# The order of two groups' chunks in the last passes of a four-layer graph network

## The edit

Group 0 below is the last group, group 1 the one before it. Only places in the table and one count of unread matmuls change. On VectorE `residual1` and `stats_y` of group 0 come ahead of `stats` 1 of group 1 (`normalise_y` and `turn_y` stay behind it). On ScalarE `normalise_y` and `turn_y` of group 0 come ahead of `normalise` 1 of group 1, and `product_q` of group 0 ahead of `turn_c` of group 1. On TensorE `turn_y` and `product_q` of group 0 (in the last group with the values, what `product_v` does elsewhere) come ahead of `turn_c` 1 of group 1. On GpSimd `stats_y` of group 0 comes ahead of `stats` 1 of group 1. The 18 unread matmuls ahead of `turn_c` 1 of group 1 are gone; the four ahead of `turn_y` 1 of group 0 stay.

```diff
-    ("mix1", 0, 0, (20, 0, 22, 11)), ("residual1", 0, 0, (0, 0, 25, 0)), ("turn_y", 1, 0, (22, 26, 28, 0)),
-    ("stats_y", 0, 0, (0, 0, 26, 13)), ("product_q", 0, 0, (23, 28, 0, 14)), ("product_k", 0, 0, (24, 29, 0, 0)),
-    ("normalise_y", 0, 0, (0, 25, 27, 0)), ("product_v", 0, 0, (11, 13, 0, 0)), ("scores", 0, 0, (27, 0, 0, 0)),
+    ("mix1", 0, 0, (20, 0, 22, 11)), ("residual1", 0, 0, (0, 0, 23, 0)), ("turn_y", 1, 0, (21, 25, 28, 0)),
+    ("stats_y", 0, 0, (0, 0, 24, 12)), ("product_q", 0, 0, (22, 27, 0, 14)), ("product_k", 0, 0, (24, 29, 0, 0)),
+    ("normalise_y", 0, 0, (0, 24, 27, 0)), ("product_v", 0, 0, (11, 13, 0, 0)), ("scores", 0, 0, (27, 0, 0, 0)),
...
-    ("stats", 0, 1, (0, 0, 19, 10)), ("residual2", 0, 1, (0, 0, 21, 0)), ("stats", 1, 1, (0, 0, 23, 12)),
-    ("turn_c", 1, 1, (21, 27, 30, 0)), ("normalise", 1, 1, (0, 24, 13, 0)), ("products_s", 0, 1, (0, 0, 29, 0)),
+    ("stats", 0, 1, (0, 0, 19, 10)), ("residual2", 0, 1, (0, 0, 21, 0)), ("stats", 1, 1, (0, 0, 26, 13)),
+    ("turn_c", 1, 1, (23, 28, 30, 0)), ("normalise", 1, 1, (0, 26, 13, 0)), ("products_s", 0, 1, (0, 0, 29, 0)),
...
-    ("elu", 0, 1, (0, 37, 36, 15)), ("stats", 2, 1, (0, 0, 38, 16)), ("normalise", 2, 1, (0, 39, 24, 0)),
+    ("elu", 0, 1, (0, 37, 36, 15)), ("stats", 2, 1, (0, 0, 38, 16)), ("normalise", 2, 1, (0, 39, 25, 0)),
...
             def turn_c(g, n):
                 c = third(g)
                 if n == 1:
-                    spin_last(g, 18, 0)
+                    spin_last(g, 0, 0)
                     spin_end(g, 42)
```

## The program it belongs to

```python
def reference(x, adj, ...):
    x = _layernorm(x + _L0_gnn_ref(x, adj, adj, ...))      # three gated steps (z, r, tanh)
    x = _layernorm(x + _L1_gnn_ref(x, adj, Wq, Wk, Wv))    # rel = adj.T * (q k^T), each row over its norm, times v
    x = _layernorm(x + _L2_gnn_ref(x, w_qkv, ...))         # 8 heads, masked softmax; o @ w_proj; o + ln(o)
    x = _layernorm(x + _L3_gnn_ref(x, W, a, beta, adj))    # masked softmax of s1 + s2; elu(att @ h + beta * h)
    return x

def _L1_gnn_ref(...):
    rel = adjacency.T[None] * jnp.einsum('bnd,bmd->bnm', q, k)
    rel = rel / jnp.linalg.norm(rel, axis=2, keepdims=True)
    return jnp.einsum('bnm,bmd->bnd', rel, v)
```

## Where the time went without the edit

| | |
|---|---|
| time, median of 3 | 1471.54 us |
| profiled execution, its own time | 1471.26 us |
| its span, first to last instruction | 1469.3 us |
| mean granted TensorE clock | 0.996 |
| busy: TensorE, weight loads | 97%, 83% |
| busy: VectorE, ScalarE, GpSimd | 76%, 61%, 26% |
| chain that ended last: TensorE, VectorE, ScalarE | 85%, 9%, 3% |

### One profiled run, no edit

How to read it: one execution, slowest core, us unless ns; L and a number is a source line. 1 busy time by engine, 2 the same in 40 slices (tenths; PEclk the granted TensorE clock), 3 DMA queues, 4 the chain that set the end, 5 groups by cost and what they waited for, 6 DMA issues and landing times.

```text
span 1469.3 us, 30607 instructions
## 1 busy us (share of the span) xinstructions
PE 1422.8 (97%) x11758; PEld 1222.7 (83%) x11758; DVE 1115.3 (76%) x2702; ACT 902.1 (61%) x1640; POOL 382.3 (26%) x367
## 2 busy tenths in 40 slices
PE   7999999999999999999999999999999999999986
PEld 6778788888888888888888888888888888888764
DVE  4555678878787877878788787877878787787876
ACT  4555566666666666666666666666666656666442
POOL 4111221403132141313314131230423124042212
PEclk9999999999999999999999999999999999999998
DMA  5000000001000000100000010000001000000000
GB/s 170 1 29 1 30 2 16 30 1 44 1 14 29 14 29 0 43 0 14 29 14 29 0 43 0 14 29 14 29 0 43 0 14 29 4 24 0 15 1 29
DMA packets 29339, 30.43 MB, mean 21 GB/s; under 512 B 1808, under 2 KB 28176, under 8 KB 29296
## 3 DMA queue, kind: packets, MB, share of 16 engines
q1 hardware_dynamic: 28672, 29.43, 6.1%
q0 software_dynamic: 624, 0.40, 0.1%
HBM read 21.44 MB, written 8.39 MB: 20 GB/s over the span
## 4 chain that ended last, share of the span: by engine, by line
PE 85%; DVE 9%; ACT 3%; issue 2%; POOL 0%; DMA 0%; DVEq 0%; SPq 0%; ACTq 0%; POOLq 0%
PE psA L572 45%; PE psB L572 9%; PE psB L587 6%; PE psC L587 5%; PE psA L634 4%; PE psA L686 3%; PE psB L764 2%; PE psB L696 2%; PE psB L826 2%; PE psC L896 2%; DVE h_tok L1234 1%; ACT vbd L1070 1%; PE psB L749 1%; DVE al L1199 1%; PE psC L696 1%
## 5 line engine op out<-in xcount | busy, mean ns | idle before, releaser
L438 POOL TENSOR_TENSOR hl<-tr,hh 128x512 fp32r<-128x512 f32 x96 | 122.5, 1296 | 423.9 <-ACT hh L981 423.9
L969 ACT COPY tz<-psA 128x512 f32<-128x512 f32 x96 | 56.3, 587 | 123.1 <-PE psA L572 123.1
L1204 DVE SCALAR_TENSOR_TENSOR tr<-tr,h 128x512 f32<-128x512 f32 x96 | 76.3, 805 | 56.4 <-ACT tr L977 56.3
L977 ACT ACTIVATE tr<-psA,bias_r 128x512 f32<-128x512 f32 x96 | 66.0, 688 | 71.0 <-PE psA L572 71.0
L1199 DVE TENSOR_TENSOR al<-psA,ah 128x512 fp32r<-128x512 f32 x96 | 62.1, 685 | 57.6 <-ACT ah L964 57.6
L992 ACT ACTIVATE th<-psA,bias_h 128x512 f32<-128x512 f32 x96 | 66.0, 688 | 58.0 <-PE psA L572 57.5
L1191 DVE TENSOR_TENSOR hl<-h,hh 128x512 fp32r<-128x512 f32 x96 | 63.3, 687 | 43.5 <-ACT hh L959 42.0
L1210 DVE TENSOR_TENSOR tz<-psA,tz 128x512 f32<-128x512 f32 x96 | 66.2, 690 | 32.4 <-PE psA L572 32.4
L450 POOL TENSOR_TENSOR ln_rsA<-ln_veA,minus_half 128x4 f32<-128x4 f32 x16 | 20.0, 1248 | 251.5 <-DVE ln_nmA L1252 251.5
L572 PE MATMUL psA<-hh,u3h 128*128 128x512 f32 x192 | 80.0, 417 | 5.5 <-DVE al L1199 5.5
L1216 DVE TENSOR_TENSOR th<-th,h 128x512 f32<-128x512 f32 x96 | 66.6, 693 | 20.3 <-ACT th L992 20.3
(11 more groups left out here) (286 smaller groups left out, 4551.1 us busy)
## 6 DMA issues: line engine op xcount, KB each, us to landing
x_in<-in_x_dram SPq DMA_DIRECT2D x16, 512.0 KB, 4.0
x_res<-in_x_dram SPq DMA_DIRECT2D x16, 512.0 KB, 3.4
out_dram<-y SPq DMA_DIRECT2D x15, 512.0 KB, 3.1
probs<-in_L_gnn_w_w_dram SPq DMA_DIRECT2D x2, 512.0 KB, 5.8
y<-in_L_gnn_w_qkv_dram SPq DMA_DIRECT2D x2, 384.0 KB, 10.7
probsT<-in_L_gnn_u_w_dram SPq DMA_DIRECT2D x2, 256.0 KB, 6.7
probsT<-in_L_gnn_w_w_dram SPq DMA_DIRECT2D x1, 512.0 KB, 8.4
out_dram<-tr SPq DMA_DIRECT2D x1, 512.0 KB, 2.9
```

The costliest lines, as they stand in the source:

```text
L438: nc.gpsimd.tensor_tensor(rhl[:, f, :], rh[:, f, :], rhh[:, f, :].bitcast(F32), ALU.subtract).then_inc(rhl_ready.s, 1)
L969: nc.scalar.copy(tz[:, f, :], psA[:, f, :]).then_inc(u_copied.s, 1)
L977: nc.scalar.activation(tr[:, f, :], psA[:, f, :], ACT.Tanh, bias=bias_r[:, f:f + 1], scale=0.5).then_inc(tr_ready.s, 1)
L1204: nc.vector.scalar_tensor_tensor(out=rh[:, f, :], in0=tr[:, f, :], scalar=1.0, in1=h[:, f, :], op0=ALU.add, op1=ALU.mult).then_inc(rh_read ...
```

## Expected

Small steps of VectorE, GpSimd and ScalarE were taken to end nearly all TensorE waits in the last passes; 0.9 us (late copy, net) plus 2.3 us (clock) gave +3.2 us, 1474.7 us, range 1471.4 to 1477.8.

## Measured

Run time stayed within half a per cent, up by 0.20%.

The kernel with the change takes 1474.54 us (median of 14 runs, 1471.57 to 1475.34) and the kernel before 1471.91 us (14 runs beside them, 1470.84 to 1472.68): ratio 1.0020, 95% interval 1.0013 to 1.0027. It is slower by 2.6 us. In a later series of runs the same two took 1475.08 us (12 runs) and 1471.44 us (23 runs), ratio 1.0022, interval 1.0012 to 1.0033.

A forecast was written before the change was run, and what follows sets the result against it.

The forecast's parts named there:

- What bounds: Last passes: nearly all waits for TensorE end on small steps of VectorE, GpSimd or ScalarE.
- The gain: VectorE's residual of the last group: moved statistics stood over a wait for rnorm; 1.1 us freed, q products 0.6 earlier.
- The 0.5 us that the moved statistics were to take back: Moved statistics stand ahead of VectorE's odd tiles of the last group, losing about 0.5 us of the 1.1 freed.
- The late copy: Other group's turned tokens, copied behind four vbd copies: spread_s at 1412.1 for 1411.16, logits and softmax 0.9 us later.
- The clock: TensorE empty an estimated 5.7 us; clock falls, q products and values partly at half clock: 1.5 to 3.5, 2.3 summed.
- The sum: Whole kernel: 0.9 us for the late copy plus 2.3 us for the clock, +3.2 us together, 1474.7 us.
- The other case of the prediction: Clock holds, spread_s doesn't wait for turned tokens: 1470.6 us; faster by over 0.2% was given 0.06.

## Review

### Why the time came out as predicted, and which steps did not

The kernel after is 2.6 us slower. The main cause is the removal of the 18 unread matmuls in front of TensorE's wait, in this new order. With them put back, 22 ahead of the last group's turned tokens, the changed kernel took 1471.95 us beside 1470.96 us of the kernel before, a ratio of 1.0005 with an interval of 0.9993 to 1.0016; without them it was 1.0020 and, in a second series, 1.0022. Read in the profiled executions from the start of the mixed sum (rel times v of the last group, ahead of all that moved) to the last group's softmax, 3.12 us are lost:

| | us |
|---|---|
| q products start earlier | -0.82 |
| q products (TensorE's first products of the last group) partly at half clock (4.22 for 3.14) | +1.08 |
| the other group's turned tokens behind the values, their copy behind ScalarE's four copies of the values (start of the values to spread_s, the step that waits for these tokens, 7.42 for 5.69) | +1.73 |
| a hole in the scores, TensorE standing still between the 120th and the 121st of 128 small matmuls (spread_s to softmax 4.03 for 2.90) | +1.13 |

The first and the third row come from the new order, the hole from the removal. The half clock on the q products is in all four profiles of the new order with the wait empty, but not only there: with the 18 put back the profiled execution had it too (4.34 us, the softmax 1.17 us earlier than in the change, all of it the hole). But 8 of 24 executions of the new order with a filled wait kept a mean clock of 0.997 or 0.998, at 1467.38 to 1468.90 us, and none of the 50 with it empty did. So the hole's 1.1 us is read directly; the clock's share of the 2.6 us is read from these counts and from a pair with the same number of instructions, 1471.95 us with the wait filled and 1473.11 us with it left empty, whose intervals overlap a little.

**What bounds.** The prediction said that small steps of VectorE, GpSimd and ScalarE end nearly all waits there. The waits are as it said: VectorE's residual waits for rnorm, TensorE's turned tokens for ScalarE's y, spread_s for the copy, and what is lost up to the softmax is carried to the end, 3.12 of 3.19 us. But 2.2 of the 3.12 us lie in TensorE's own stream, 1.08 us in slower q products and 1.13 us in the hole, so small steps of the others are not all that bounds.

**The gain.** The prediction said that the other group's statistics stood over a wait for rnorm, so that only 1.1 us come free and 0.6 us of it reach the q products. The residual started 1.17 us earlier, with VectorE idle 1.12 us for rnorm, and the q products 0.82 us earlier, 1.06 us where the wait was filled and the transposes ran at full clock (12.05 for 13.11). Right in mechanism, low in size. The 0.5 us that the moved statistics were to take back they took from VectorE's half of the tiles (its part starts 0.62 us earlier than before and ScalarE's 1.16), but the q products lost only 0.1 us by that where the clock was full.

**The late copy.** The prediction said that spread_s would wait for the turned tokens' copy, 0.9 us net of the gain. It does: the copy ended at 1413.96 and spread_s began at 1414.06. Net of the gain at full clock it is 1.73 - 1.06 = 0.67 us. With TensorE turning these tokens between q products and values, and their copy ahead of the four vbd copies, the softmax started 1.15 us earlier, the clock falling nearly alike in both.

**The clock.** The prediction expected a fall in a wait of 5.7 us, with q products and values partly at half clock, and put 2.3 us into its sum for it. TensorE stood for 5.77 us, the clock was at 0.50 from about 1395.1 to 1405.4, and the price was 1.08 us on the q products and 0.24 us in the transposes ahead of them, 1.3 us: too high by 1.0 us, as the last five of twelve q products and all the values were at full clock again. Where the fall comes is not fixed: 0.4 us behind the last of the four unread matmuls here, 3.4 us behind it in a second profile of the same kernel (granted clock 0.87 from 1401 to 1402, the four done at 1398.35), where q products to values took 4.02 us. The Trainium skill, TensorE: Matmul & The Clock Gate, section What's actually happening, says that the throttled level is the default and that activity releases it; the trace agrees, as the clock came back only after the last group's turned tokens and seven of the q products had run. That the empty wait matters is seen in all the runs: with it (the change, the same with 18 tiny matmuls or 36 semaphore increments that restore the number of instructions, the old order without its 18) none of 62 executions has a mean clock over 0.995, and with the wait filled (the kernel before, and the new order with 22) 24 of 82 have 0.997 or 0.998. A filled wait doesn't hold the clock in each execution; it makes holding it possible.

In the profiles the clock fall costs more in the new order, 1.3 us against 0.56. In the old order the removal alone gave a ratio of 1.0005 (0.9995 to 1.0015). Its profile loses 1.38 us up to the softmax, 0.56 us of it ahead of the q products and 0.90 us by the hole: the slow stretch fell on the transposes and the four unread matmuls, and the q products took 3.16 us. So neither the new order with a filled wait nor the removal in the old order is told from the kernel before by its medians, and both together are; the intervals don't exclude that the two small losses simply add.

**What was missed.** The prediction had no term for the hole in the scores. This is the step that its reasoning lacks. TensorE stops behind the 120th of 128 scores for 1.48 us, which delays the softmax by 1.1 us. It was in all three profiles that lack the 36 instructions of the 18 matmuls (the change twice, 1.48 and 1.58 us; the old order without them, 0.92 us) and in none of the five that have that many: the kernel before, the two with 22 unread matmuls, the one with 18 tiny matmuls, and the one with 36 semaphore increments, which compute nothing and yet took the hole away (1473.54 us beside 1475.08 us). So the number of TensorE instructions ahead of the scores decides. That it is a block of the program that arrives late is the likeliest reading. Windows of the kernel before, then of the kernel after, whose last two numbers are the share and the rate (GB/s) of the DMA engines:

```profile
1406.00:1407.00 1.00, 1.00 (x10) 1.00 (x10) 1.00 (x7) 0.26 (x1) 0.00 (x0) 1.00 0.08 16
1407.00:1412.00 5.00, 4.84 (x41) 3.91 (x39) 1.60 (x5) 3.40 (x6) 0.00 (x0) 1.00 0.00 0
```

```profile
1404.00:1408.00 4.00, 4.00 (x22) 3.45 (x21) 3.77 (x16) 2.37 (x5) 1.06 (x1) 0.83 0.00 0
1408.00:1412.00 4.00, 4.00 (x30) 3.69 (x29) 0.00 (x0) 2.34 (x4) 0.00 (x0) 1.00 0.00 0
1415.00:1416.00 1.00, 1.00 (x111) 1.00 (x93) 0.93 (x3) 0.00 (x0) 0.00 (x0) 1.00 0.06 16
```

The traffic there is that of the instruction queue, 30 packets and 0.49 MB in the whole span, 16 KB each. Before, such a packet moves at 1406.9, 5.2 us ahead of the scores at 1412.10; after, none moves until 1415.3, and the scores start at 1414.67. The other profiles agree: in all five without the hole the packet moves 5.2 to 6.1 us ahead of the first score, and in all three with it 0.0 to 0.6 us behind the first score, and TensorE goes on 2.4 to 2.7 us behind the packet. The Trainium skill, Runtime: NRT & Kernel Launch, section Instruction fetch mechanics, says that the code is refilled in blocks of 16 KiB (256 instructions) and that the cost of crossing a boundary is mostly hidden. The size agrees with the packets here; here the crossing is not hidden, if it is this. Which engine's code a packet carries the profile doesn't say, and why a shift by 36 instructions makes it late wasn't tried.

**The sum.** The prediction gave +3.2 us. The clock was taken 1.0 us too dear, the order 0.2 us too dear, and the hole of 1.1 us was missing; the three nearly cancel, so that the time of 1474.54 us lies next to the 1474.7 us forecast is in part luck. The hit is flattered once more by the base: beside the kernel after, the kernel before took 1471.91 us and not 1471.54 us, so the change cost 2.6 us where 3.2 was forecast. The other case of the prediction, the clock held and the copy not waited for, was given as 1470.6 us, while 1471.54 less the 1.1 us freed is 1470.4 us; it did not come about.

### What to carry to other kernels

Matmuls whose result nobody reads can matter twice, as activity for the clock and as a number of instructions; take them out in a run of their own, and when an order is changed move them to the new wait instead of dropping them. Ahead of a move, ask what the moved work stood over (here a wait for rnorm, so 2.25 us of moved statistics freed only 1.17 us), and where it lands behind long copies on another engine. Compare traces from a point that the change can't touch: here the kernels were 0.9 us apart before the first changed instruction.

### What the runs showed of the hardware that was not expected

- A hole of 0.9 to 1.6 us in TensorE's stream, with no releaser in the profile, that comes and goes with 36 instructions placed some 15 to 25 us ahead of it, even if these are semaphore increments. In all eight profiles the hole is there exactly where a 16 KB packet of the instruction queue moves behind the first score and not 5 us ahead of it.
- 36 semaphore increments on TensorE's sequencer kept its array without a matmul for 4.66 us; the four unread matmuls behind them started 7.0 us after the mixed sum and not 3.4.
- With the same instructions ahead of it, the clock fell at 1378 in one execution (0.76 in that stretch) and stayed at 1.00 in another. Executions of the kernel before lay between 1467.94 and 1474.36 us on one chip, with mean clocks from 0.997 down to 0.993, the fastest at the highest clock.
- The clock fell on the q products also in the two executions profiled with 22 unread matmuls in the wait, though TensorE had only 1.0 us empty behind the mixed sum and 1.7 us in front of the turned tokens.
